# One root for blocks 0 and 1, and the last block's work dealt out anew

**Profiler page.** One profiled execution on the slowest core, in us unless ns is written; L12 is line 12 of the kernel. 1 busy time (PEld: TensorE's weight loads), 2 busy tenths in 40 slices (PEclk: granted clock), 3 DMA queues, 4 the chain that ended last, 5 costly groups with the idle time before them and its releaser, 6 DMA issues.

```text
span 870.7 us, 13076 instructions
## 1 busy us (share of the span) xinstructions
PE 840.3 (97%) x3945; PEld 504.6 (58%) x3945; DVE 710.4 (82%) x1703; ACT 385.5 (44%) x564; POOL 499.9 (57%) x474
## 2 busy tenths in 40 slices
PE   4899999999999999999999999999999999999995
PEld 3555555556556565556565665556655665555454
DVE  7877998787976989778887889778887799767887
ACT  4544444344444443444443444444434444344662
POOL 5756547744566457564466546674465655673561
PEclk9999999999999999999999999999999999999995
DMA  3214350333205341243303342053112434020001
GB/s 88 49 26 110 76 146 14 72 87 83 47 14 119 73 115 38 62 94 74 74 13 72 86 104 83 14 126 89 42 33 49 101 73 122 13 74 2 0 13 37
DMA packets 40278, 56.69 MB, mean 65 GB/s; under 512 B 6928, under 2 KB 17168, under 8 KB 39696
## 3 DMA queue, kind: packets, MB, share of 16 engines
q1 hardware_dynamic: 40208, 55.86, 26.5%
HBM read 4.33 MB, written 1.05 MB: 6 GB/s over the span
## 4 chain that ended last, share of the span: by engine, by line
PE 86%; DVE 8%; issue 3%; POOL 2%; ACT 0%; DMA 0%; ACTq 0%; DVEq 0%; POOLq 0%
PE o_ps L791 27%; PE max L754 16%; PE st L770 13%; PE st L773 13%; PE misc L716 3%; PE misc L693 3%; PE misc L646 2%; PE misc L648 2%; PE misc L647 2%; POOL acc L1382 1%; PE misc L659 1%; DVE acc L1106 1%; PE misc L661 1%; PE misc L660 1%; DVE part_max L1075 1%
## 5 line engine op out<-in xcount | busy, mean ns | idle before, releaser
L1382 POOL TENSOR_TENSOR acc<-acc,probs 128x512 f32<-128x512 f32 (+5 forms) x256 | 342.5, 1338 | 196.3 <-ACT probs L926 181.1
L926 ACT ACTIVATE probs<-st 128x1024 f32<-128x1024 f32 (+1 forms) x320 | 280.8, 895 | 366.5 <-PE st L773 361.9
L1075 DVE TENSOR_REDUCE part_max<-max 128x1 f32<-128x512 f32 x384 | 253.6, 681 | 41.9 <-PE max L754 41.0
L791 PE MATMUL o_ps<-probs,v 128*64 128x512 f32 (+3 forms) x1280 | 271.2, 543 | 2.8 <-POOL probs L1357 2.7
L1106 DVE TENSOR_TENSOR acc<-acc,probs 128x512 f32<-128x512 f32 (+1 forms) x192 | 164.7, 858 | 2.1 <-POOL probs L1357 1.1
L791 PEld LDWEIGHTS o_ps<-probs,v 128*64 128x64 f32 x1280 | 76.7, 136 | 127.3 <-issue 84.6
L1378 POOL TENSOR_TENSOR acc<-probs 128x512 f32<-128x512 f32 (+2 forms) x32 | 54.1, 1691 | 92.7 <-ACT probs L926 92.7
L1080 DVE TENSOR_REDUCE part_max<-max 128x1 f32<-128x256 f32 (+1 forms) x188 | 76.4, 406 | 14.8 <-PE max L754 13.5
L1357 POOL TENSOR_SCALAR_AFFINE_SELECT probs<-probs 128x256 f32<-128x256 f32 x128 | 60.6, 474 | 47.3 <-ACT probs L926 46.2
L994 DVE TENSOR_TENSOR stage<-misc,stage 128x512 fp32r<-128x512 f32 x56 | 38.7, 691 | 43.9 <-ACT stage L880 43.1
L1081 DVE CUSTOM_DVE_ANT_0 junk<-max,mask_qk 128x128 f32<-128x128 f32 x252 | 70.5, 280 | 4.7 <-PE max L754 4.7
(11 more groups left out here) (203 smaller groups left out, 1268.4 us busy)
## 6 DMA issues: line engine op xcount, KB each, us to landing
kx_1a<-stage SPq DMA_DIRECT2D x32, 128.0 KB, 2.3
kx_1b<-stage SPq DMA_DIRECT2D x32, 128.0 KB, 2.3
qx_1a<-stage SPq DMA_DIRECT2D x32, 128.0 KB, 2.2
qx_1b<-stage SPq DMA_DIRECT2D x32, 128.0 KB, 2.3
v<-xn SPq DMA_DIRECT2D x4, 1024.0 KB, 4.6
kx_0a<-stage SPq DMA_DIRECT2D x24, 128.0 KB, 2.3
kx_0b<-stage SPq DMA_DIRECT2D x24, 128.0 KB, 2.3
qx_0a<-stage SPq DMA_DIRECT2D x24, 128.0 KB, 2.3
```

Source lines behind the costliest of these rows:

```text
L791: mm = pe.matmul(o_ps[HEAD * h:HEAD * (h + 1), c0:BLOCK], v_sb[pair.parity][:, j, HEAD * h:HEAD * (h + 1)], probs[u % RING][:, h, c0:BLOCK ...
L926: act.activation(probs[u % RING][:, :, c0:BLOCK], st_ps[u % 2][:, :, c0:BLOCK], ACT.Exp, scale=SCALE).then_inc(probs_done, 1)
L1075: dve.tensor_reduce(part_max[:, b, row, ch:ch + 1], logits[:, :], AX.X, ALU.max).then_inc(max_taken, 1)
L1382: pool.tensor_tensor(to[:, :, c0:BLOCK], to[:, :, c0:BLOCK], probs[u % RING][:, heads, c0:BLOCK], ALU.add).then_inc(acc_pool, 1)
```

**Starting point.**

| | before |
|---|---|
| time, median of 3 | 874.36 us (873.0 to 876.28) |
| the profiled execution | 872.55 us, span 870.7 us |
| TensorE busy | 840.3 us (97%) |
| VectorE, GpSimd, ScalarE busy | 710.4, 499.9, 385.5 us |
| granted TensorE clock, mean | 0.984 |
| TensorE busy from 780 to 820 us | 37.16 of 40 us |
| TensorE busy from 820 to 850 us | 29.52 of 30 us, VectorE 26.44 |
| TensorE busy from 850 to 871 us | 12.15 of 21 us, granted clock 0.56 |
| measuring of block 0 (four statistics, four aggregations) | 0.86 and 0.38 us |
| GpSimd's last two additions to acc | from 850.41 us, 1.49 us |
| VectorE's bias addition of block 3, 128x512 | 0.68 us |

**Task.**

```python
x = x + attention(layernorm(x), Wq, Wk, Wv, Wo, bo)      # softmax(q k^T / 8, causal) v, then @ Wo + bo
n = layernorm(x)
scale = maximum(act_scale, 1e-5)
n_int = clip(round(n / scale), -127, 127)
n_dq = nan_to_num(n_int * scale, posinf=1e4, neginf=-1e4)
x = x + (n_dq @ (ternary_weight - 1).T + bias)
```

**Change tried.** In the table of the middle pairs, the first projection of k for the next pair moves from step 5 to step 1, two v projections move from steps 1 and 10 to steps 10 and 15, and "out" of block 3 moves from step 4 to 5; the weight load of wo now follows the first q. In the last pair, blocks 0 and 1 share one root at step 26 (before: 18 and 26), and their measuring and clipping move to match. Block 2 is limited in its clip at step 41 (before: partly at step 38, with the join at 41). In the last block, ScalarE scales head B into o_norm and VectorE adds that in one go; GpSimd rounds and unscales the second half, and adds the biases of blocks 2 and 3; VectorE clips the last block in two halves, each with its own count for TensorE. The cut leaves out the declarations of semaphores and of a column of zeros.

```diff
@@ -93,29 +93,28 @@
 EVENTS = {
-    1: ("v", 0, 6), 2: ("sum", -1, 3), 4: ("out", -1, 3), 5: ("k", 1, 0), 6: ("sum", 0, 0), 8: ("shift", 0, 2),
-    9: ("k", 1, 1), 10: ("v", 0, 7), 11: ("q", 1, 0), 12: ("out", 0, 0), 13: ("q", 1, 1), 14: ("sum", 0, 1),
-    16: ("v", 1, 0), 17: ("k", 1, 2), 18: ("out", 0, 1), 19: ("q", 1, 2), 20: ("v", 1, 1), 21: ("shift", 0, 3),
+    1: ("k", 1, 0), 2: ("sum", -1, 3), 5: ("out", -1, 3), 6: ("sum", 0, 0), 8: ("shift", 0, 2),
+    9: ("k", 1, 1), 10: ("v", 0, 6), 11: ("q", 1, 0), 12: ("out", 0, 0), 13: ("q", 1, 1), 14: ("sum", 0, 1),
+    15: ("v", 0, 7), 16: ("v", 1, 0), 17: ("k", 1, 2), 18: ("out", 0, 1), 19: ("q", 1, 2), 20: ("v", 1, 1), 21: ("shift", 0, 3),
     22: ("v", 1, 2), 24: ("v", 1, 3), 25: ("k", 1, 3), 26: ("sum", 0, 2), 28: ("v", 1, 4),
...
 LAST_EVENTS = {
-    27: ("qturn", 0, 0), 28: ("prod", 0, 0), 34: ("xturn", 0, 3), 35: ("qturn", 0, 1), 36: ("prod", 0, 1),
+    31: ("qturn", 0, 0), 32: ("prod", 0, 0), 34: ("xturn", 0, 3), 35: ("qturn", 0, 1), 36: ("prod", 0, 1),
     41: ("heads", 0, 3), 42: ("qturn", 0, 2), 48: ("prod", 0, 2), 49: ("qturn", 0, 3),
...
-LAST_ROOTS = {18: (0,), 26: (1,), 34: (2,), 45: (3,)}
+LAST_ROOTS = {26: (0, 1), 34: (2,), 45: (3,)}
 LAST_WORK = {
-    16: ("measure", 0), 19: ("invert", 0), 21: ("measure", 1), 22: ("round", 0), 24: ("clip", 0), 27: ("invert", 1),
-    29: ("round", 1), 31: ("measure", 2), 32: ("clip", 1), 35: ("invert", 2), 38: ("round and limit", 2), 41: ("join", 2),
-    43: ("measure", 3), 44: ("bias", 2), 46: ("invert", 3), 47: ("round", 3), 48: ("clip", 3),
-    50: ("bias", 3),
+    21: ("measure", 0), 22: ("measure", 1), 27: ("invert", 0), 29: ("round", 0), 30: ("clip", 0), 31: ("round", 1),
+    32: ("clip", 1), 33: ("measure", 2), 35: ("invert", 2), 38: ("round", 2), 41: ("clip", 2),
+    43: ("measure", 3), 46: ("invert", 3), 47: ("round", 3), 48: ("clip", 3),
 }
 LAST_HELP = {
-    20: ("normalise", 0), 28: ("normalise", 1), 37: ("normalise", 2), 41: ("root set", 3), 46: ("normalise", 3),
+    28: ("normalise", 0), 30: ("normalise", 1), 37: ("normalise", 2), 41: ("root set", 3), 46: ("normalise", 3),
 }
@@ -361,6 +364,26 @@
+        def block_rows(ts):
+
+            return xn[:, ts[0]:ts[-1] + 1, :].rearrange("p t d -> p (t d)")
+
+        def rounded(eng, ts):
+
+            return eng.tensor_scalar(block_rows(ts), block_rows(ts), per_scale[:, :], ROUND, ALU.mult, ALU.add)
+
+        def unscaled(eng, ts):
+
+            at = P * (ts[0] % PER_BLOCK)
+            return eng.tensor_scalar(unclipped[:, at:at + P * len(ts)], block_rows(ts), ROUND, scale_used[:, :],
+                                     ALU.subtract, ALU.mult)
+
+        def add_block_bias(eng, b):
+
+            x2 = x_sb[:, PER_BLOCK * b:PER_BLOCK * (b + 1), :]
+            bias = fbias_sb[:, :].rearrange("p (o d) -> p o d", o=1).to_broadcast((P, PER_BLOCK, DIM))
+            return eng.tensor_tensor(x2, x2, bias, ALU.add)
+
         def head_banks():
@@ -611,12 +634,12 @@
                         place(kind, of, arg)
-                        if kind == "k" and arg == 0:
+                        if kind == "q" and arg == 0:
                             load_wo(of)
-                            if (of + 1).exists:
-                                load_qkv(of + 1)
+                        elif arg == 0 and (of + 1).exists:
+                            load_qkv(of + 1)
                     elif kind == "shift" and not (arg == 1):
@@ -722,8 +745,8 @@
                 elif kind == "qturn":
-                    pe.wait_ge(quant_done, arg + 1)
-                    for to, at in last_banks(kind, arg):
+                    for n, (to, at) in enumerate(last_banks(kind, arg)):
+                        pe.wait_ge(quant_done, arg + n + 1)
                         for c in range(at.start, at.stop, P):
@@ -896,6 +919,17 @@
                     act.mul(shift[arg % 2][:, :], misc[0:2 * PER_BLOCK, 0:P], -1.0).then_inc(drained["shift"], 1)
+                elif kind == "heads":
+                    act.wait_ge(filled["out"], BLOCKS * PAIRS - 1)
+                    act.wait_ge(rec_done, BLOCKS * PAIRS)
+                    for n, (bank_of, h, rs) in enumerate(head_banks()):
+                        if h == A:
+                            continue
+                        act.wait_ge(filled["heads"], n + 1)
+                        for r in rs:
+                            ins = act.activation(o_norm[:, P * r:P * (r + 1)], bank_of[:, P * r:P * (r + 1)], ACT.Identity,
+                                                 bias=zero[:, :], scale=rec[:, PER_BLOCK * h + r:PER_BLOCK * h + r + 1])
+                    ins.then_inc(heads_b, 1)
                 elif kind == "qturn" and arg < BLOCKS - 1:
@@ -1016,18 +1050,23 @@
                     dve.wait_ge(filled["sums"], 1)
-                    link(dve.reciprocal(rec[:, 0:2 * PER_BLOCK], st_ps[0][:, 0, 0:2 * PER_BLOCK]))
+                    dve.reciprocal(rec[:, 0:2 * PER_BLOCK], st_ps[0][:, 0, 0:2 * PER_BLOCK]).then_inc(rec_done, 1)
+                    dve.wait_ge(rec_done, BLOCKS * PAIRS)
                     dve.wait_ge(drained["xturn"], 1)
                     for n, (bank_of, h, rs) in enumerate(head_banks()):
+                        if h == B:
+                            continue
                         dve.wait_ge(filled["heads"], n + 1)
...
                                                            in1=x_t, op0=ALU.mult, op1=ALU.add)
-                        if n < 3:
-                            link(ins)
-                    ins.then_inc(drained["out"], 1)
+                    link(ins)
+                    ts = slice(PER_BLOCK * arg, PER_BLOCK * (arg + 1))
+                    dve.wait_ge(heads_b, 1)
+                    dve.tensor_tensor(x_sb[:, ts, :], x_sb[:, ts, :], o_norm.rearrange("p (t d) -> p t d", d=DIM),
+                                      ALU.add).then_inc(drained["out"], 1)
                 elif kind == "qturn" and arg == BLOCKS - 1:
@@ -1036,6 +1075,8 @@
                     ts = slice(PER_BLOCK * arg, PER_BLOCK * (arg + 1))
+                    if arg >= BLOCKS - 2:
+                        dve.wait_ge(biased, arg - 1)
                     for n, (bank_of, at) in enumerate(last_banks(kind, arg)):
@@ -1173,46 +1214,43 @@
                 own = [t for t in ts if t not in helped_tiles(b)]
-
-                def added(ts):
-                    x = xn[:, ts[0]:ts[-1] + 1, :].rearrange("p t d -> p (t d)")
-                    return dve.tensor_scalar(x, x, per_scale[:, :], ROUND, ALU.mult, ALU.add)
-
                 if own:
                     link(normalise(dve, own))
-                    added(own)
-                dve.wait_ge(xn_helped, b + 1)
-                added(helped_tiles(b)).then_inc(round_done, 1)
+                    rounded(dve, own).then_inc(round_done, 1)
+                else:
+                    dve.wait_ge(xn_helped, b + 1)
+                    rounded(dve, ts).then_inc(round_done, 1)
                 dve.wait_ge(round_done, b + 1)
-            def limit(b):
-                ts = block_tiles(b)
-                xq = xn[:, ts.start:ts.stop, :].rearrange("p t d -> p (t d)")
-                link(dve.tensor_scalar(unclipped[:, :], xq, ROUND, scale_used[:, :], ALU.subtract, ALU.mult))
-                link(dve.tensor_scalar(above[:, :], unclipped[:, :], 0.0, top[:, :], ALU.max, ALU.min))
-
-            def join(b):
+            def clip(b):
+                halves = (0, 2) if b == BLOCKS - 1 else (0,)
                 if b >= 2:
...
                     dve.wait_ge(w_done, PAIRS)
-                ins = dve.scalar_tensor_tensor(out=quant[b % 2][:, :], in0=unclipped[:, :], scalar=0.0, in1=above[:, :],
-                                               op0=ALU.min, op1=ALU.add)
-                if b < BLOCKS - 1:
-                    link(ins)
-                    ins = dve.tensor_scalar(quant[b % 2][:, :], quant[b % 2][:, :], bottom[:, :], None, ALU.max)
-                ins.then_inc(quant_done, 1)
-                dve.wait_ge(quant_done, b + 1)
+                for n, r in enumerate(halves):
+                    ts = range(PER_BLOCK * b + r, PER_BLOCK * (b + 1) - (2 if len(halves) > 1 and not n else 0))
+                    at = slice(P * r, P * r + P * len(ts))
+                    if n:
+                        dve.wait_ge(half_unclipped, 1)
+                    else:
+                        link(unscaled(dve, ts))
+                    link(dve.tensor_scalar(above[:, at], unclipped[:, at], 0.0, top[:, :], ALU.max, ALU.min))
+                    ins = dve.scalar_tensor_tensor(out=quant[b % 2][:, at], in0=unclipped[:, at], scalar=0.0,
+                                                   in1=above[:, at], op0=ALU.min, op1=ALU.add)
+                    if b < BLOCKS - 1:
+                        link(ins)
+                        ins = dve.tensor_scalar(quant[b % 2][:, :], quant[b % 2][:, :], bottom[:, :], None, ALU.max)
+                    ins.then_inc(quant_done, 1)
```

(40 more changed lines are left out.)

**After the run.** The edit cost 2.0% of the run time.

The changed kernel took 891.93 us (median of 4, 889.4 to 893.51) beside 873.68 us for the kernel before in the same rounds: a ratio of 1.0202, with a 95% interval of 1.0168 to 1.0237. It is 18 us slower. The profiled execution took 891.49 us, its span is 889.6 us.

A forecast was written before the change was run, and what follows sets the result against it. TensorE was taken to bound the kernel almost throughout, busy for 840.3 of 870.7 us. Gains of 2.0 + 0.7 + 0.6 = 3.3 us, all in the last pair, took 874.4 to 871.1 us, range 867.8 to 874.8.

The forecast's parts named there:

- the first one: Table of events: moving loads, copies and projections within one pair takes no matmul away, so no gain was given.
- One root for blocks 0 and 1: Last pair, first stretch: one later root removes TensorE's 1.96 us wait and five small VectorE operations; 2.0 us gained.
- Block 2 limited behind the last additions: Last pair, second stretch: limiting after the last additions, for which the sums wait 0.78 us; 0.7 us gained.
- Half of the heads' scaling on ScalarE: Tail: four of eight pieces go to ScalarE, costing a further VectorE addition of about 0.68 us; nearly even.
- The last quantisation in halves, with GpSimd's help: Tail: pipelined halves and two biases off VectorE could give 1.5 us; with GpSimd work beside VectorE's, 0.6 us gained.
- The strongest way to the other side: Last pair: packed steps 27 to 33 cost 3 us net, GpSimd's biases 1 us: 878 us; slower by over 0.5%: 0.08.

**Why the prediction was wrong.**

The prediction was 871.1 us (867.8 to 874.8); measured were 891.93 us, beside 873.68 us for the kernel before. A kernel slower by over 0.5% had been given a chance of 0.08.

The step that failed was the first one: "The change in the table of events moves loads, copies and projections between places of one pair and takes no matmul away, so I give it no gain." I gave it no loss either, and so did not look at the places; I took the work that the change moves to lie from about 795 us on, but this table is used in every pair from the second to the last. With that table and the order of the weight loads as the only change the kernel took 891.24 us against 873.06 us: 18.2 us, which is the whole measured difference. The main cause is one v projection that moved from step 10 to step 15, right behind the sum of block 1 at step 14. Both use the same bank of PSUM (misc), and TensorE has to stand still until VectorE has transposed, inverted, spread and divided with what lies there. Moved alone, this entry took the kernel to 883.35 us, 10.3 us slower; moved to step 23, where no sum stands just ahead of it, it took 872.99 us, no difference. The stop is 2.24 us in each of three pairs (the entry has work in every second pair only), and in two of them TensorE's granted clock fell behind it (mean 0.95 over the stretch, 1.00 in the third), which added about 1.6 us each.

The second cause, of the remaining 7.9 us, is the output product of block 3, one step later than before. With it put back from step 5 to step 4 in the new table, the kernel took 883.37 us instead of 891.24 us. At step 4 it filled a time in which TensorE otherwise waits 0.87 us for VectorE to empty a bank, seven times; by the traces that makes 6.2 of the 7.9 us. The traces of these two kernels also differ by 1.6 us in the clock behind one stop, and no run says whether that belongs to the edit.

The order of the table could have been read as a dependency: the event ahead of each one says whose bank it must wait for, and the trace of the kernel before had the price. These are rows of its pair 2 (start us, us, engine, line, instruction):

```profile
287.96 0.59 PE L694 MATMUL misc<-acc,ones 128*64 128x512 f32 x1
...
289.63 0.39 PE L773 MATMUL st<-qy_0b,ky_0b 128*128 128x512 f32 x1
...
291.53 0.67 DVE L1066 TENSOR_TENSOR o_norm<-o_raw,misc 128x512 f32<-128x512 f32 x1
```

The sum of block 1 is through at 288.55 us and the division at 292.20 us, so for 3.7 us the bank is taken. TensorE has done the four score matmuls of the next step at 290.02 us, so a projection placed behind these has to wait 2.2 us for the bank, which is the stop that was measured. Two steps behind the sum, where a v projection of the odd pairs stands, it is late enough: in pair 3 that projection starts at 391.39 us, 4.6 us behind the end of the sum, and waits for nothing.

Point by point for the last pair, where 3.3 us were forecast as gained. With the last pair's changes alone the kernel took 874.27 us against 873.06 us, 1.2 us more. Its trace is 1.5 us late before any edited work begins and 0.4 us more at the end, and in the trace of the whole change the last pair comes out 0.1 us ahead; so the last pair is about even, and where the rest of the 1.2 us comes from is open.

- One root for blocks 0 and 1, forecast at 2.0 us gained. From the division of block 1 to that of block 2 the changed kernel takes 26.54 us instead of 30.43 us, so 3.9 us are gained there, nearly twice the forecast. TensorE's idle time falls from 2.81 to 0.40 us (the wait of 1.96 us shrinks to 0.39 us, and one of 0.81 us is gone), and its busy time from 27.62 to 26.14 us, as the mean granted clock was 0.94 before and is 1.00 now. The prediction named the wait and left out the slow matmuls behind it. But VectorE, as the prediction said, was already full behind it, and there the same work cost more than the 1.2 us that I took for it: from that division to ScalarE's last copy of the attention output it takes 32.33 us instead of 27.53 us. TensorE is idle for 4.6 us of that, before for 0.5 us: it waits 0.79 and 1.91 us for exponentials and 1.19 us for the clipped input of block 0. The 1.91 us come from the statistics of block 2, which are late, so that ScalarE stands 2.61 us with the root's table loaded and no exponential can pass. Net 0.9 us are lost by these starts. With this part put back and the other changes of the last pair kept, the kernel took 873.76 us against 874.27 us, which is no difference clear of the noise.
- Block 2 limited behind the last additions, forecast at 0.7 us gained: right in kind. With the late changes of the last pair alone (block 2's limiting, the heads, the halves and the biases), the reciprocal of the sums starts 3.27 us behind ScalarE's last copy of the attention output, and 3.69 us before: 0.4 us gained. With the joint root as well, in the changed kernel, it is 2.58 us: 1.1 us gained.
- Half of the heads' scaling on ScalarE, forecast as even: with the late changes alone the statistics of block 3 start 2.88 us behind that reciprocal, and 3.76 us before: 0.9 us gained. ScalarE takes 0.40 us for each of its pieces and works beside VectorE's four.
- The last quantisation in halves, with GpSimd's help, forecast at 0.6 us gained: 1.5 us lost. The prediction named the contention, with a drift of 1.13 us beside a GpSimd addition, and undersized it. GpSimd's two small operations took 0.62 and 1.14 us, and its bias addition stood beside VectorE's clipping, which took 1.39 us. The Trainium skill, "GPSIMD Engine Reference", Key points, says that GpSimd shares its SBUF interfaces with VectorE and contends with VectorE instructions that are in a perf mode with two ports or have two SBUF inputs. The trace agrees as far as it shows the operation slowed: 1.39 us beside a GpSimd addition of 1.26 us, against 0.45 us for the same VectorE operation on the other half. In which mode that operation ran it does not show, and no run moved the addition away, so this price is read from the trace and not from an experiment. The halves themselves gave nothing, as VectorE copies the first half's transposes out only after it has clipped the second half.

The strongest way to the other side was put in the last pair too, at 878 us: VectorE's additions and the exponentials held up by 3 us more than is gained, the tail by 1 us. Something like it happened there, with 0.9 us net and 1.5 us, but it is not what made the kernel slow.

**What to carry to other kernels.**

In a schedule that is a table, every moved entry is a changed neighbour: ask for each which bank or buffer it takes over, who has still to finish with it, and how many steps that lasts, above all where the entry repeats in every loop. An entry can also be worth its place as filler while another engine catches up. A stop of TensorE is to be counted with the slow matmuls behind it, and a GpSimd operation beside a chain of small VectorE operations with the waiting that it makes there.

**What the runs showed of the hardware.**

With the one v projection moved right behind the sum, the same stop of 2.24 us had two prices in one execution: in pairs 2 and 4 the granted clock over the following stretch was 0.95 and the stretch took 34.63 and 34.56 us, in pair 6 it was 1.00 and the stretch took 33.03 us. The work in the three is the same. In the changed kernel the clock was 0.54 for the 3.7 us behind the first of its stops, of 2.25 us. Four kernels have this stop, three times each: behind ten of the twelve the mean clock of the stretch is 0.95, and behind two it is 1.00, both in pair 6. A stop of 1.96 us in the last pair of the kernel before was followed by a clock of 0.53 over 3.5 us. So the price of a stop is not its length alone, and the same stop can cost 1.6 us more or not; which of the two it is, no run here settles.
